# A sum over keys with its operands exchanged: softmax numerators as the moving side in fp32r parts, the output weight after the sum

## The chip, the cores and the metric

The kernel runs on one core of a Trainium2 chip. The metric is the device time of one execution in microseconds (us), here the median of three runs; less is better. The engines are PE (matrix products, with weight loads PEld beside them), DVE (vector), ACT (activations), POOL (GpSimd) and SP (here only DMA issues). SBUF is the working memory; the eight PSUM banks of 128 x 512 fp32, `bank[0]` to `bank[7]`, take what PE writes.

## The reference

Four batches of 512 tokens, 128 features. A time encoding plus a type embedding goes into four independent heads; each head is a chain of four layers on its own copy of x:

```
for each head h, each layer l:             # 4 x 4 = 16 pairs, on 4 batches: 64 units
    xn = layernorm(x, g, b)
    q, k, v = xn@wq + bq, xn@wk + bk, xn@wv + bv
    a = softmax(q k^T / sqrt(128), masked keys left out)
    x = x + (a v) @ wo + bo
h = layernorm(mean of the heads)
h = h + softmax(y y^T) y,   y = layernorm(h)
h = h + a mixture of 16 experts with a capacity, on layernorm(h)
```

All in fp32.

## The kernel before, in words

A unit is one (pair, batch): unit n is pair g = n // 4 and batch b = n % 4. The pairs run with the layer outermost, so pairs 0 to 3 are the first layer of the four heads. `X[:, h, b, :]` holds the residual of head h: tokens of a chunk on the partitions, four chunks of 128 features on the free axis.

The weights are folded per pair: wq, wk, the norm's scale and bias become one matrix (`g_hi`, `g_lo`), wv and wo become `wvo` (`fold_1`, `fold_2` on PE, `fold_matrix` and `weight_biases` on POOL, copies on ACT). For one unit then:

- DVE takes the row statistics (`row_stats`, L854 and L859), POOL makes `rstd` from them (`normaliser`, L1139 and L1142), DVE writes the normalised rows `z` with a 1 in column 0 (L902).
- PE turns z (`turn_z`, L390) into bank XB; ACT copies it twice, rounded to fp32r as `zh` (L659) and in full as `zT` (L660); DVE makes the rest `zl` (L891). An fp32 number is so carried as two fp32r parts, and a product takes three fp32r matmuls (high x high, high x low, low x high) in place of one fp32 matmul, which is recorded as two.
- PE forms the values, `zT` times `wvo` (`values`, L398); ACT copies them to `val` (L675), which has a column of ones at its end.
- PE projects z (`project`, L407 to L409) into bank TB; ACT writes `th` (L681), DVE `tl` (L896).
- A rough score in one fp32r matmul per query block (`rough_scores`, L382) gives the row maxima (`maxima` on DVE, L848), which are put into a row of TB (`inject`, L416; ACT L668).
- The full scores (`scores`, L356 to L358), three fp32r matmuls per key block, come with keys on the partitions; ACT takes the exponential (`exps`, L642) into `prob[kc]`.
- The sum over keys (`times_values`, L369) uses 128x128 blocks of `prob` as weights and `val` with its ones column as the moving side, in fp32; it gives the weighted values and the sum of the exponentials for queries on the partitions.
- DVE takes reciprocals (L877, L878) and adds to the residual (L885).

A step works on five units at once, as lists written out by hand in each engine's `step`: scores of unit n, sums of units n-1 and n, rough scores of n+1, turning, values and projection of n+2, z of n+3, statistics of n+4. Each engine carries its list out in order; semaphores join them. Units 4 to 59 run in a loop of four units, the rest is written out. In the last pair POOL adds the heads up (`head_sums`, L1155), and DVE norms the result (`heads_norm`, `encoder_output`, L950 to L974), which the last attention (L512 to L524) and the experts read. `attended` (L997 to L1000) ends the last attention of one batch.

## Time and profile before

| | us |
|---|---|
| median of 3 runs | 794.37 (793.99 to 794.63) |
| span of the profiled execution, first to last instruction | 791.8 |
| of it before the first full scores | 37.9 |
| of it after the scores of the last unit begin | 110.7 |
| granted TensorE clock, mean over the span | 1.000 |

The median stands 2.6 us above the span of the profiled execution; that part lies outside of the instructions. The views used below: the page's totals (busy time of each engine, its share of the span, instructions), the chain that ended last (followed back from the last instruction), the same chain piece by piece in order of time, windows (busy time of each engine in a stretch), lines (groups of instructions with the mean duration of one), and the timeline. A duration in the timeline reaches to the modelled end of an instruction, so pipelined neighbours overlap; a price per piece is read from start to start.

### The profile page before, as it was taken

The page shows a single profiled execution, that of the slowest core. Times are in us where ns is not written, and L with a number is a line of the kernel's source. Part 1 is how long each engine was busy: PE and PEld are TensorE (multiplying, and loading weights), DVE is VectorE, ACT ScalarE, POOL GpSimd, SP SyncE. Part 2 cuts the span into 40 slices and gives each one's busy share as a digit, 9 for nine tenths or more (in the row PEclk, how much of TensorE's full clock was granted, in tenths as well). Part 3 has the DMA queues.
Part 4 walks back from the last instruction along what each step waited for, and adds up shares of the span by engine and source line. Part 5 has one row for each costly group of instructions (what it writes and reads, how often), then busy time and mean ns, then how long its engine had stood idle before and what let it go on. Part 6 is the DMA issues. An engine that isn't in the chain of part 4 may idle for free.

```text
span 791.8 us, 17078 instructions
## 1 busy us (share of the span) xinstructions
PE 767.9 (97%) x5035; PEld 653.5 (83%) x5035; DVE 601.4 (76%) x2251; ACT 439.4 (55%) x783; POOL 141.6 (18%) x275
## 2 busy tenths in 40 slices
PE   4899999999999999999999999999999999989998
PEld 3688888888888888888888888888888888867886
DVE  7978777777777777777777777777777778886896
ACT  2365555555555555555556555555555555556752
POOL 4132211111111111111111111111111108131000
PEclk9999999999999999999999999999999999999999
DMA  6210000000000000000000000000000000000000
GB/s 195 87 47 14 2 15 0 13 0 13 0 13 0 13 0 13 0 13 0 13 0 13 0 13 0 13 0 10 3 1 13 0 0 1 1 1 1 15 20 20
DMA packets 14694, 11.49 MB, mean 15 GB/s; under 512 B 1648, under 2 KB 12464, under 8 KB 14512
## 3 DMA queue, kind: packets, MB, share of 16 engines
q1 hardware_dynamic: 14432, 10.71, 4.4%
q10 hardware_dynamic: 240, 0.52, 0.2%
q8 instruction: 11, 0.18, 0.1%
q14 instruction: 11, 0.09, 0.0%
HBM read 7.02 MB, written 1.05 MB: 10 GB/s over the span
## 4 chain that ended last, share of the span: by engine, by line
PE 89%; DVE 9%; issue 1%; POOL 1%; ACT 0%; DMA 0%; SPq 0%; DVEq 0%
PE bank L369 27%; PE bank L398 9%; PE bank L382 8%; PE bank L358 7%; PE bank L356 7%; PE bank L357 7%; PE bank L390 3%; PE bank L416 2%; PE bank L583 2%; PE bank L584 2%; PE bank L407 2%; PE bank L409 2%; PE bank L408 2%; PE bank L585 2%; PE bank L427 1%; DVE stats L854 1%
## 5 line engine op out<-in xcount | busy, mean ns | idle before, releaser
L369 PEld LDWEIGHTS bank<-val,prob 128*128 128x128 f32 x2048 | 257.9, 191 | 14.1 <-ACT prob L642 0.3
L848 DVE CUSTOM_DVE_ANT_0 bank<-bank,key_mask 128x512 f32<-128x512 f32 x256 | 173.9, 709 | 119.3 <-PE bank L382 119.0
L369 PE MATMUL bank<-val,prob 128*128 128x129 f32 x2048 | 259.3, 275 | 0.0
L642 ACT ACTIVATE prob<-bank,key_bias 128x512 f32<-128x512 f32 x256 | 175.9, 687 | 103.7 <-PE bank L358 94.6
L382 PE MATMUL bank<-zh,th 128*128 128x512 f32 x256 | 117.0, 487 | 1.5 <-ACT th L681 0.8
L356 PE MATMUL bank<-th,zh 128*128 128x512 f32 x256 | 108.8, 425 | 0.0
L681 ACT ACTIVATE th<-bank,some_key 128x512 fp32r<-128x512 f32 x64 | 44.0, 688 | 111.5 <-PE bank L409 111.5
L358 PE MATMUL bank<-th,zl 128*128 128x512 f32 x256 | 101.0, 395 | 0.0
L357 PE MATMUL bank<-tl,zh 128*128 128x512 f32 x256 | 100.6, 393 | 0.0
L1139 POOL TENSOR_TENSOR veps<-mv,eps_in 128x4 f32<-128x4 f32 x64 | 13.0, 203 | 461.4 <-DVE mv L859 461.4
L398 PE MATMUL bank<-wvo,zT 128*128 128x128 f32 x512 | 76.0, 293 | 1.2 <-ACT zT L660 1.2
L885 DVE SCALAR_TENSOR_TENSOR X<-bank,rsum,X 128x128 f32 (+1 forms) x240 | 67.6, 344 | 9.2 <-DVE rsum L878 5.1
L902 DVE TENSOR_SCALAR z<-X,mv,rstd 128x127 f32 (+1 forms) x256 | 74.2, 354 | 0.0
L398 PEld LDWEIGHTS bank<-wvo,zT 128*128 128x128 f32 x512 | 63.6, 195 | 9.1 <-ACT zT L660 1.6
L659 ACT CAST zh<-bank 128x512 fp32r<-128x512 f32 x64 | 37.6, 587 | 57.8 <-PE bank L390 57.8
L1142 POOL TENSOR_TENSOR rstd<-veps,half 128x4 f32<-128x4 f32 x64 | 65.5, 1023 | 6.1 <-POOL veps L1139 2.2
L382 PEld LDWEIGHTS bank<-zh,th 128*128 128x128 f32 x256 | 49.1, 192 | 15.6 <-DVE mcol L848 12.9
L358 PEld LDWEIGHTS bank<-th,zl 128*128 128x128 f32 x256 | 48.1, 188 | 11.1
L854 DVE BATCH_NORM_STATS2 stats<-X 128x6 f32 (+1 forms) x256 | 55.4, 280 | 0.1
L357 PEld LDWEIGHTS bank<-tl,zh 128*128 128x128 f32 x256 | 48.6, 190 | 7.2
L356 PEld LDWEIGHTS bank<-th,zh 128*128 128x128 f32 x256 | 48.7, 190 | 4.3
L896 DVE SCALAR_TENSOR_TENSOR tl<-bank,some_key,th 128x512 fp32r<-128x512 f32 x64 | 47.8, 746 | 5.7 <-ACT th L668 5.7
(163 smaller groups left out, 1043.0 us busy)
## 6 DMA issues: line engine op xcount, KB each, us to landing
X<-X SPq DMA_DIRECT2D x4, 768.0 KB, 3.8
mask_b<-in_mask_BS_i SPq DMA_DIRECT2D x1, 1024.0 KB, 4.5
w_raw<-in_L_tok_Wq SPq DMA_DIRECT2D x16, 64.0 KB
w_raw<-in_L_tok_Wk SPq DMA_DIRECT2D x16, 64.0 KB
w_raw<-in_L_tok_Wv SPq DMA_DIRECT2D x16, 64.0 KB
w_raw<-in_L_tok_Wo SPq DMA_DIRECT2D x16, 64.0 KB
out_h<-acc_out SPq DMA_DIRECT2D x16, 64.0 KB, 1.5
ids_b<-in_x ACTq DMA_DIRECT2D x1, 256.0 KB, 3.4
```

The costliest lines, as they stand in the source:

```text
L356: pe.matmul(o, zh[b][:, ks], th[b % 2][:, :], start=True, stop=False)
L357: pe.matmul(o, zh[b][:, ks], tl[b % 2][:, :], start=False, stop=False)
L358: pe.matmul(o, zl[b][:, ks], th[b % 2][:, :], start=False, stop=True).then_inc(sc_ready, 1)
L369: mm = pe.matmul(OB[c // 2][:, c % 2, :], prob[kc][:, c * P:(c + 1) * P], val[b][:, kc, :], start=(kc == 0 and c % 2 == 0), stop=(kc == NC ...
L382: pe.matmul(SA[c % 2][:, :], th[b % 2][:, c * P:(c + 1) * P], zh[b][:, :], start=True, stop=True).then_inc(sa_ready, 1)
L398: mm = pe.matmul(XB[:, c * P:(c + 1) * P], zT[b][:, c * P:(c + 1) * P], wvo[:, :], start=True, stop=True)
L642: act.activation(prob[kc][:, :], SC[kc % 2][:, :], ACT.Exp, bias=key_bias[:, b * NC + kc:b * NC + kc + 1]).then_inc(exp_done, 1)
L848: dve.tensor_tensor_reduce(out=sa, in0=sa, in1=key_mask[:, b, :], scale=1.0, scalar=-3e38, op0=ALU.add, op1=ALU.max, accum_out=mcol[:, c:c ...
L854: ins = dve.bn_stats(stats[i][:, c, :], x[:, c * P:(c + 1) * P])
L885: ins = dve.scalar_tensor_tensor(out=xs, in0=OB[c // 2][:, c % 2, 0:P], scalar=rsum[:, c:c + 1], in1=xs, op0=ALU.mult, op1=ALU.add)
L902: ins = dve.tensor_scalar(z[nxt3[1] % 2][:, c, 1:P], X[:, nxt3[0] % H, nxt3[1], c * P + 1:(c + 1) * P], mv[nxt3[1] % 2][:, c, 0:1], rstd[n ...
L1142: pool.tensor_tensor(rstd[i][:, :], veps[i][:, :], half[:, :], ALU.pow).then_inc(rstd_ready, 1)
```

## The change

The sum over keys is made transposed. Before, values were formed first and summed with `prob` as weights. Now the rows z themselves are the weights, in fp32r parts `rh` and `rl`, and the exponentials are the moving side, in parts `ph` and `pl`: for each of the four key blocks three fp32r matmuls of 128x512 accumulate into bank 6 (TT), features on the partitions, queries on the free axis (`sum_keys`). ACT copies the sum to `tsum`; PE multiplies it by `wvo` in fp32 into bank 7 (`output`), which brings the queries back onto the partitions. Because column 0 of z is 1, column 0 of the output is the sum of the exponentials, and the residual takes only columns 1 to 127, with column 0 of the weight subtracted beforehand (`output_weights` on POOL); a norm does not see the common shift that this leaves out. `values`, `times_values`, the copies `zT` and `val` and the one-row write of th (L668) go; t_low waits for the injected row and th instead.

The new work: ACT splits the exponentials (`exps_high`) and POOL makes the low part (`exps_low`); DVE splits the rows (`rows_high`, `rows_low`); z itself moves from DVE to ACT (`normal_z`, with `negmean` and `shift` from POOL's `z_factors`); `zl` is made from the bank and not from a copy (`z_low`). The first layer's z, the same for all heads, is made once per batch: `has_norm` is false for units 4 to 15, and `norm_of` counts the norms. The sums of unit n-1 stand in step n as a whole, the output and the update of the residual in step n+2 of its unit (before: n+1), and steps run to NU + 1 = 65. The heads are added up over the last three pairs (`head_sum`), the end's norms take their turns among POOL's subtractions (`norm_factors`). The loop is gone: all steps are written out in each engine's program. SP's loads are the same, one wait later (`wvo_ready`). Some buffers share memory, and set-up moves accordingly.

The diff, cut to its core (a removed function is shown by its first line; blank lines left out):

```diff
--- before.py
+++ after.py
...
+        TT = bank[6]
+        OT = bank[7][:, :].rearrange("p (c d) -> p c d", c=NC)
...
-        wvo = sb("wvo", [P, P])
+        wvo_raw = sb("wvo_raw", [P, P])
+        wvo = [sb(f"wvo{i}", [P, P]) for i in range(2)]
...
+        negmean = [sb(f"negmean{i}", [P, NC]) for i in range(2)]
+        shift = [sb(f"shift{i}", [P, NC]) for i in range(2)]
         z = [sb(f"z{i}", [P, NC, P]) for i in range(2)]
...
+        rh = [sb(f"rh{i}", [P, NC, P], F32R) for i in range(4)]
+        rl = [sb(f"rl{i}", [P, NC, P], F32R) for i in range(4)]
...
+        ph = [sb(f"ph{i}", [P, S], F32R) for i in range(NC)]
+        pl = [sb(f"pl{i}", [P, S], F32R) for i in range(NC)]
+        tsum = sb("tsum", [P, S])
...
+        def has_norm(u):
+            return 0 <= u < B or H * B <= u < NU
+        def norm_of(u):
+            return u % B if u < H * B else u - (H - 1) * B
...
+        STEPS = range(-4, NU + 2)
...
-                at_least(sp, w_ready, gw)
+                at_least(sp, wvo_ready, gw)
...
-            def times_values(u, kc):
...
             def turn_z(u):
-                g, b, n = u
-                at_least(pe, z_ready, n + 1)
-                at_least(pe, v_copied, n)
-                for c in range(NC):
-                    mm = pe.transpose(XB[:, c * P:(c + 1) * P], z[b % 2][:, c, :], ident)
+                pe.wait_ge(z_ready, norm_of(u) + 1)
+                at_least(pe, zlo_ready, norm_of(u))
...
-            def values(u):
...
             def project(u):
-                g, b, n = u
-                at_least(pe, zlo_ready, n + 1)
-                at_least(pe, tl_ready, n)
+                b = u % B
+                pe.wait_ge(g_ready, u // B + 1)
+                pe.wait_ge(zlo_ready, norm_of(u) + 1)
+                at_least(pe, tl_ready, u)
...
+            def sum_keys(u, kc):
+                b = u % B
+                pe.wait_ge(pl_ready, NC * u + kc + 1)
+                if kc == 0:
+                    pe.wait_ge(rows_split, norm_of(u) + 1)
+                    at_least(pe, tsum_ready, u)
+                    if u == 0:
+                        pe.wait_ge(x_ready, B)
+                pe.matmul(TT[:, :], rh[b][:, kc, :], ph[kc][:, :], start=(kc == 0), stop=False)
+                pe.matmul(TT[:, :], rl[b][:, kc, :], ph[kc][:, :], start=False, stop=False)
+                pe.matmul(TT[:, :], rh[b][:, kc, :], pl[kc][:, :], start=False, stop=(kc == NC - 1)).then_inc(av_done, 1)
+            def output(u):
+                pe.wait_ge(tsum_ready, u + 1)
+                pe.wait_ge(wvo_ready, u // B + 1)
+                at_least(pe, x_updated, u)
+                for c in range(NC):
+                    mm = pe.matmul(OT[:, c, :], tsum[:, c * P:(c + 1) * P], wvo[u // B % 2][:, :], start=True, stop=True)
+                mm.then_inc(out_ready, 1)
...
-            def step(g, j):
...
+            def step(n):
+                now, nxt, nxt2, last, last2 = n, n + 1, n + 2, n - 1, n - 2
+                if is_unit(now): scores(now, 0)
+                if is_unit(nxt): rough_scores(nxt, 0)
+                if is_unit(nxt): rough_scores(nxt, 1)
+                if pair_of(n, 3) is not None: fold_1(pair_of(n, 3), norms_to(nxt))
+                if pair_of(n, 2) is not None: fold_2(pair_of(n, 2), norms_to(nxt))
+                if is_unit(last2): output(last2)
+                if is_unit(last): sum_keys(last, 0)
+                if is_unit(nxt): rough_scores(nxt, 2)
+                if is_unit(now): scores(now, 1)
+                if is_unit(nxt): rough_scores(nxt, 3)
+                if is_unit(last): sum_keys(last, 1)
+                if has_norm(nxt2): turn_z(nxt2)
+                if n == NU - 2: turn_experts(0)
+                if n == NU - 1: turn_experts(1)
+                if is_unit(now): scores(now, 2)
+                if is_unit(nxt): inject(nxt)
+                if is_unit(last): sum_keys(last, 2)
+                if is_unit(now): scores(now, 3)
+                if is_unit(nxt2): project(nxt2)
+                if n == NU - 1: turn_experts(2)
+                if n == NU - 1: turn_experts(3)
+                if is_unit(last): sum_keys(last, 3)
...
+            def normal_z(u):
+                i = norm_of(u)
+                act.wait_ge(shift_done, i + 1)
+                at_least(act, zt_ready, i - 1)
+                at_least(act, rows_split, i - 1)
+                for c in range(NC):
+                    ins = act.activation(z[i % 2][:, c, 1:P], X[:, u // B % H, u % B, c * P + 1:(c + 1) * P], ACT.Identity,
+                                         scale=rstd[i % 2][:, c:c + 1], bias=shift[i % 2][:, c:c + 1])
+                ins.then_inc(z_ready, 1)
...
+            def exps_high(u, kc):
+                i = NC * u + kc
+                act.wait_ge(exp_done, i + 1)
+                at_least(act, av_done, i - NC + 1)
+                act.copy(ph[kc][:, :], prob[kc][:, :]).then_inc(ph_ready, 1)
+            def copy_sums(u):
+                act.wait_ge(av_done, NC * (u + 1))
+                at_least(act, out_ready, u)
+                act.copy(tsum[:, :], TT[:, :]).then_inc(tsum_ready, 1)
+            def step(n):
+                now, nxt2, nxt3, last = n, n + 2, n + 3, n - 1
+                if is_unit(now): exps(now, 0)
+                if is_unit(last): exps_high(last, 3)
+                if pair_of(n, 3) is not None: copy_fold_1(pair_of(n, 3))
+                if pair_of(n, 2) is not None: copy_fold_2(pair_of(n, 2))
+                if has_norm(nxt3): normal_z(nxt3)
+                if is_unit(now): exps(now, 1)
+                if is_unit(now): exps_high(now, 0)
+                if has_norm(nxt2): z_high(nxt2)
+                if n == NU - 2: experts_high(0)
+                if n == NU - 1: experts_high(1)
+                if is_unit(now): exps(now, 2)
+                if is_unit(now): exps_high(now, 1)
+                if is_unit(now): exps(now, 3)
+                if is_unit(nxt2): t_high(nxt2)
+                if n == NU - 1:
                     experts_high(2)
                     experts_high(3)
...
+                if is_unit(last): copy_sums(last)
+                if is_unit(now): exps_high(now, 2)
...
-                if nxt3:
-                    at_least(dve, rstd_ready, nxt3[2] + 1)
-                    at_least(dve, zt_ready, nxt3[2] - 1)
-                    for c in range(NC):
-                        ins = dve.tensor_scalar(z[nxt3[1] % 2][:, c, 1:P], X[:, nxt3[0] % H, nxt3[1], c * P + 1:(c + 1) * P],
-                                                mv[nxt3[1] % 2][:, c, 0:1], rstd[nxt3[1] % 2][:, c:c + 1],
...
+            def rows_high(u):
+                i = norm_of(u)
+                dve.wait_ge(z_ready, i + 1)
+                at_least(dve, av_done, NC * (u - B + 1))
+                dve.tensor_copy(rh[u % B][:, :, :], z[i % 2][:, :, :]).then_inc(rh_ready, 1)
+            def rows_low(u):
+                i = norm_of(u)
+                dve.wait_ge(rh_ready, i + 1)
+                dve.tensor_tensor(rl[u % B][:, :, :], z[i % 2][:, :, :], rh[u % B][:, :, :].bitcast(F32),
+                                  ALU.subtract).then_inc(rows_split, 1)
+            def z_low(u):
+                dve.wait_ge(zhi_ready, norm_of(u) + 1)
+                dve.tensor_tensor(zl[u % B][:, :], XB[:, :], zh[u % B][:, :].bitcast(F32), ALU.subtract).then_inc(zlo_ready, 1)
+            def t_low(u):
+                dve.wait_ge(inj_ready, u + 1)
+                dve.wait_ge(th_ready, u + 1)
+                dve.scalar_tensor_tensor(out=tl[u % 2][:, :], in0=TB[:, :], scalar=some_key[:, u % B:u % B + 1],
+                                         in1=th[u % 2][:, :].bitcast(F32), op0=ALU.mult, op1=ALU.subtract).then_inc(tl_ready, 1)
+            def update(u):
+                h, b = u // B % H, u % B
+                dve.wait_ge(out_ready, u + 1)
+                dve.reciprocal(rsum[:, :], OT[:, :, 0]).then_inc(rsum_ready, 1)
+                dve.wait_ge(rsum_ready, u + 1)
+                if u < H * B and h:
+                    dve.wait_ge(x_copied[b], 16)
+                if u >= NU - B:
+                    dve.wait_ge(summed, (H - 2) * B + b + 1)
+                for c in range(NC):
+                    s = slice(c * P + 1, (c + 1) * P)
+                    xs = h0[:, b, s] if u >= NU - B else X[:, h, b, s]
+                    ins = dve.scalar_tensor_tensor(out=xs, in0=OT[:, c, 1:P], scalar=rsum[:, c:c + 1], in1=xs,
+                                                   op0=ALU.mult, op1=ALU.add)
+                ins.then_inc(x_updated, 1)
+            def step(n):
+                nxt, nxt2, nxt3, nxt4, last2 = n + 1, n + 2, n + 3, n + 4, n - 2
+                if is_unit(nxt): maxima(nxt, 0)
+                if is_unit(nxt): maxima(nxt, 1)
+                if pair_of(n, 2) is not None: low_weights(pair_of(n, 2))
+                if is_unit(last2): update(last2)
+                if n == NU - 1: encoder_output(0)
+                if is_unit(nxt): maxima(nxt, 2)
+                if is_unit(nxt): maxima(nxt, 3)
+                if has_norm(nxt2): rows_high(nxt2)
+                if has_norm(nxt2): z_low(nxt2)
+                if n == NU - 2: experts_low(0)
+                if n == NU - 1: experts_low(1)
+                if is_unit(nxt): t_low(nxt)
+                if n < 0: embed(n + B)
+                if has_norm(nxt4): z_stats(nxt4)
+                if has_norm(nxt2): rows_low(nxt2)
+                if has_norm(nxt4): z_moments(nxt4)
+                if n == -4:
                     dve.wait_ge(turns_ready, 1)
...
-            def head_sums(b):
...
+            def output_weights(gw):
+                pool.wait_ge(wvo_copied, gw + 1)
+                pool.wait_ge(ld_w, 80 * (gw + 1))
+                pool.tensor_tensor(wvo_raw[0:1, :], wvo_raw[0:1, :], bo_row[:, :], ALU.add).then_inc(wvo_biased, 1)
+                pool.wait_ge(wvo_biased, gw + 1)
+                at_least(pool, out_ready, B * (gw - 1))
+                pool.tensor_scalar(wvo[gw % 2][:, 1:P], wvo_raw[:, 1:P], wvo_raw[:, 0:1], None, ALU.subtract).then_inc(wvo_ready, 1)
+            def z_factors(u):
+                i = norm_of(u)
+                m, v, r = mv[i % 2], veps[i % 2], rstd[i % 2]
+                pool.wait_ge(mv_ready, i + 1)
+                pool.tensor_tensor(v[:, :], m[:, :, 1], eps_in[:, :], ALU.add).then_inc(veps_ready, 1)
+                at_least(pool, z_ready, i - 1)
+                pool.tensor_scalar(negmean[i % 2][:, :], m[:, :, 0], -1.0, None, ALU.mult)
+                pool.wait_ge(veps_ready, i + 1)
+                pool.tensor_tensor(r[:, :], v[:, :], half[:, :], ALU.pow).then_inc(rstd_ready, 1)
+                pool.wait_ge(rstd_ready, i + 1)
+                pool.tensor_tensor(shift[i % 2][:, :], negmean[i % 2][:, :], r[:, :], ALU.mult).then_inc(shift_done, 1)
+            def exps_low(u, kc):
+                i = NC * u + kc
+                pool.wait_ge(ph_ready, i + 1)
+                pool.tensor_tensor(pl[kc][:, :], prob[kc][:, :], ph[kc][:, :].bitcast(F32), ALU.subtract).then_inc(pl_ready, 1)
+            def head_sum(k, b):
+                h = (3, 1, 2)[k]
+                pool.wait_ge(x_updated, NU - (4 - k) * B + b + 1)
+                if k:
+                    pool.wait_ge(summed, (k - 1) * B + b + 1)
+                pool.tensor_tensor(h0[:, b, :], h0[:, b, :] if k else X[:, 0, b, :], X[:, h, b, :], ALU.add).then_inc(summed, 1)
...
+            def norm_factors(n):
+                i = norm_of(NU) + n
+                pool.wait_ge(mv_ready, i + 1)
+                pool.tensor_tensor(veps[i % 2][:, :], mv[i % 2][:, :, 1], (eps_sum if NORMS[n][1] == "heads" else eps_in)[:, :],
+                                   ALU.add).then_inc(veps_ready, 1)
+                pool.wait_ge(veps_ready, i + 1)
+                pool.tensor_tensor(rstd[i % 2][:, :], veps[i % 2][:, :], half[:, :], ALU.pow).then_inc(rstd_ready, 1)
+            def step(n):
+                now, nxt3, last = n, n + 3, n - 1
+                if has_norm(nxt3): z_factors(nxt3)
+                if is_unit(last): exps_low(last, 2)
+                if n == NU: norm_factors(2)
+                if is_unit(last): exps_low(last, 3)
+                if n == NU - 1: norm_factors(0)
+                if pair_of(n, 4) is not None: fold_matrix(pair_of(n, 4))
+                if pair_of(n, 3) is not None: weight_biases(pair_of(n, 3))
+                if pair_of(n, 2) is not None: output_weights(pair_of(n, 2))
+                if 4 <= n < 8: expert_rows(n - 4)
+                if is_unit(now): exps_low(now, 0)
+                if n == NU - 1: norm_factors(1)
+                if is_unit(now): exps_low(now, 1)
+                if NU - 3 * B <= n < NU:
+                    head_sum((n - NU) // B + 3, n % B)
...
```

## Rows read from the trace of the kernel before

**Rows 1.** The page's totals: busy us, share of the span, instructions of each engine.

```profile
PE 767.9 (97%) x5035; PEld 653.5 (83%) x5035; DVE 601.4 (76%) x2251; ACT 439.4 (55%) x783; POOL 141.6 (18%) x275
```

**Rows 2.** The chain that ended last, share of the span by engine, by line.

```profile
PE 89%; DVE 9%; issue 1%; POOL 1%; ACT 0%; DMA 0%; SPq 0%; DVEq 0%
PE bank L369 27%; PE bank L398 9%; PE bank L382 8%; PE bank L358 7%; PE bank L356 7%; PE bank L357 7%; PE bank L390 3%; PE bank L416 2%; PE bank L583 2%; PE bank L584 2%; PE bank L407 2%; PE bank L409 2%; PE bank L408 2%; PE bank L585 2%; PE bank L427 1%; DVE stats L854 1%
```

**Rows 3.** Windows, four steady units: stretch, length, busy us of each engine (instructions).

```profile
381.61:422.57 40.96, 40.96 (x280) 35.38 (x279) 30.54 (x115) 23.42 (x40) 6.23 (x14) 1.00 0.02 6
```

**Rows 4.** The chain piece by piece, one steady unit: start us, us, what.

```profile
401.98 1.09 PE bank L398 x8
...
406.24 0.23 PE bank L356
...
406.94 0.89 PE bank L369 x8
407.83 0.24 PE bank L382
408.07 0.44 PE bank L390 x4
...
409.63 0.61 PE bank L382 x2
...
411.93 1.09 PE bank L398 x8
```

**Rows 5.** Lines, ACT: line, tiles, shapes, count, busy us, mean ns of one.

```profile
L642 ACT ACTIVATE prob<-bank,key_bias 128x512 f32<-128x512 f32 x256 | 175.9, 687 | 103.7 <-PE bank L358 94.6
...
L668 ACT ACTIVATE th<-bank,some_key 1x512 fp32r<-1x512 f32 x64 | 42.4, 663 | 2.5 <-PE bank L416 2.5
...
L659 ACT CAST zh<-bank 128x512 fp32r<-128x512 f32 x64 | 37.6, 587 | 57.8 <-PE bank L390 57.8
...
L627 ACT ACTIVATE wave<-h,half_pi 128x256 f32<-128x256 f32 x4 | 2.0, 503 | 0.0
```

**Rows 6.** Timeline, ACT at the end; DVE and POOL in a steady unit: start us, us.

```profile
711.41 1.64 ACT L693 ACTIVATE x<-h,shift_of,factor_of 128x127 f32<-128x127 f32 x4 [1.01 <-DVE shift_of L956]
...
405.05 0.86 DVE L854 BATCH_NORM_STATS2 stats<-X 128x6 f32 x4
...
406.52 0.20 POOL L1139 TENSOR_TENSOR veps<-mv,eps_in 128x4 f32<-128x4 f32 x1 [8.64 <-DVE mv L859]
...
406.80 1.01 POOL L1142 TENSOR_TENSOR rstd<-veps,half 128x4 f32<-128x4 f32 x1
```

**Rows 7.** Timeline, DVE and POOL before and during POOL's head sums.

```profile
648.67 0.68 DVE L891 TENSOR_TENSOR zl<-zT,zh 128x512 fp32r<-128x512 f32 x1
...
649.93 1.11 DVE L902 TENSOR_SCALAR z<-X,mv,rstd 128x127 f32 x4
...
658.37 1.10 DVE L891 TENSOR_TENSOR zl<-zT,zh 128x512 fp32r<-128x512 f32 x1
...
659.00 2.97 POOL L1155 TENSOR_TENSOR h<-h,X 128x512 f32<-128x512 f32 x2
...
659.40 0.74 DVE L896 SCALAR_TENSOR_TENSOR tl<-bank,some_key,th 128x512 fp32r<-128x512 f32 x1
...
660.06 4.59 DVE L902 TENSOR_SCALAR z<-X,mv,rstd 128x127 f32<-128x127 f32 x4
...
661.93 1.29 POOL L1155 TENSOR_TENSOR h<-X 128x512 f32<-128x512 f32 x1
...
663.23 1.42 DVE L902 TENSOR_SCALAR z<-X,mv,rstd 128x127 f32<-128x127 f32 x1
```

**Rows 8.** Timeline, the end of the units on DVE and PE.

```profile
678.11 1.13 DVE L885 SCALAR_TENSOR_TENSOR h<-bank,rsum,h 128x128 f32<-128x128 f32 x4
...
681.13 0.19 PEld L356 LDWEIGHTS bank<-th,zh 128*128 128x128 f32 x1
...
703.64 0.14 DVE L997 RECIPROCAL rsum<-bank 128x2 f32<-128x2 f32 x1
```

501 lines of the change are left out of this document (182 added, 319 removed).

## The prediction

> **What bounds the kernel now.** I read the page's totals first: PE is busy 97 % of the span, DVE 76 %, ACT 55 %, POOL 18 % [rows 1]. A busy PE need not be the bound, so the chain that ended last comes next: 89 % of it lies on PE, and its largest line, 27 %, is L369, the sum over keys that this change replaces [rows 2]. The windows view of four steady units shows PE never idle in 40.96 us, with DVE busy 30.54, ACT 23.42 and POOL 6.23; per unit that is 10.24 us, of which DVE fills 7.64, ACT 5.86, POOL 1.56 [rows 3]. So in the unit loop PE sets the pace and the others have room, POOL by far the most. The chain, cut fine, gives the price of each PE piece by start-to-start time [rows 4]: a 128x512 fp32r matmul 0.23, one key block of L369 (four fp32 products, eight records) 0.89, the values product (L398) 1.09, the transposes of one unit (L390) 0.44. A unit without weight folding takes 9.95 us (401.98 to 411.93); 0.14 of it is the pair of rough scores that waits for a maximum (0.61 for two, against 0.24 for one that does not wait).
>
> **The change part by part, PE.** Sum over keys: four blocks at 0.89 = 3.56 become twelve fp32r matmuls at 0.23 = 2.76, so 0.80 less per unit, 51 us over 64 units. The new shape is that of the scores in every operand, so I take their price; the bounds are 0.22 (L357: 7 % of the span over 256 records [rows 2]) and 0.24. Output weight: L398 leaves (1.09) and a product of the same shape comes, fp32 128x128 times 128x128, four to a unit: nothing. Norms shared: units 4 to 15 take no new z, so twelve times 0.44 = 5 us leave PE. The unit without folding should then need 9.95 - 0.80 = 9.15, or 9.01 if the 0.14 stall goes too, which gives up to 9 us more over 64 units.
>
> **The other engines have to fit under 9.15 us** (9.44 with folding averaged in). ACT loses the zT and val copies (0.59 each) and the one-row write of th (0.66); it gains four copies of the exponentials, the normalisation of z and one copy of the sums. No row shows a 128x512 copy from SBUF on ACT; it lies between the PSUM copy, 0.59, and the 0.69 of an activation with a bias operand, and twice the 128x256 one from SBUF (0.50) would be an upper end of 1.0 [rows 5]. I take 0.60. The normalisation has a row of its shape, 1.64 for four [rows 6]. ACT: 5.86 - 1.84 + 2.40 + 1.64 + 0.59 = 8.65. That fits, narrowly, and durations overstate it; at the upper end of 1.0 it would be 10.2 and ACT the bound. DVE loses z (1.11) and one reciprocal, and gains rows_high (a one-input copy, about 0.4, between 0.3 and 0.7) and rows_low (0.68, the price of zl): 7.64 - 1.25 + 1.1 = 7.5. POOL gains four two-input subtractions of 128x512. Its nearest row is the head sum: two of them in 2.97 while DVE is in the way, 1.29 alone; I take 1.33 with the gap [rows 7]. With 0.2 each for negmean and shift and about 0.25 per unit for output_weights: 1.56 + 5.32 + 0.65 = 7.5. That it writes fp32r has no row; of the two in 2.97 one is then at least 1.5, about 1.6 if the other takes 1.33. The twelve last pairs of head sum and subtraction come to about 9 us a step and more where a fold matrix falls in: 2 us in all.
>
> **The stall that I expect: POOL against DVE.** While POOL ran head sums without a break, z on DVE took 4.59 us instead of 1.11 and zl 1.10 instead of 0.68, while tl, which reads a bank, kept its 0.74 [rows 7]. The pieces of z follow the ends of POOL's instructions: 661.93 + 1.29 = 663.22, and the next piece begins at 663.23. The changed kernel moves z off DVE and makes zl read the bank, so those two are safe; but rows_high and rows_low read SBUF alone, and POOL is now busy most of the step. Following the orders from the start of a step: the maxima of key blocks 2 and 3 end near 5.4 us, rows_high comes next, and POOL begins exps_low(now,0) near 5.3. If POOL is first, rows_high waits for the rest of it, about 1.2 us. Behind it on DVE stand z_low and t_low, and PE's project, due near 7.7, waits for both. z_low can't start before 6.4 anyway (transpose, then z_high), so the first 0.5 is free and up to 0.7 reaches PE. If DVE is first, nothing does. The two are within my error, so I take half: 0.3 per step for 52 steps, 15 us; ends 0 and 40 (0.75 each). rows_low, behind z_stats, has about 0.5 of slack in the loop t_low, z_moments, z_factors, normal_z, z_high, z_low, t_low, which sums to some 8.6 us: statistics, rows_low and moments 1.9, z_factors 1.8, normal_z 1.6, an exponential, a copy and z_high 1.8, z_low and t_low 1.4 [rows 5 to 7].
> The Trainium skill says the same of these ports (SBUF — State Buffer, section Who interferes with whom): whichever starts first holds the shared pair for the whole instruction and the other is blocked, also where DVE has two SBUF inputs. By that rule both new DVE instructions stand behind a subtraction in every step, which is the second rival below.
>
> **The drain.** update(u) moves from step u+1 to u+2, and the norms of the encoder's output with it. Before, DVE runs without a pause that matters from update(61) at 678.11 to the first attention sum at 703.64, and scores(63) begin on PE at 681.13: 22.5 us from there [rows 8]. After, update(61) comes some 2.2 us into step 63, 5 us later against the scores. In the chain behind it POOL's rstd now stands between subtractions: norm_factors(1) blocks exps_low(63,1) until the first row of outputs is normed (about 10.6), then two subtractions and a head sum (4.0) precede norm_factors(2); each encoder_output meets a running subtraction once (about 1.2). And update(63) stands behind encoder_output(2), while the first tail_values waits for it, where PE worked beside it before. I arrive at 38 us from scores(63) to the first attention sum: 15 more, ends 7 and 19.
>
> **The start.** The first z waits for output_weights(0) (about 1.0), two small POOL operations (0.4) and a normalisation 0.5 longer, while the values product (1.09) no longer stands on PE: +1, ends -1 and +3. Written-out programs: nothing, since the chain gives issue 1 % over looped and written-out parts alike [rows 2]; ends -4 and +4. The extra DMAs: none; load_pair waits for wvo_ready instead of w_ready, more than two steps ahead of its use.
>
> **Sum,** against the profiled 791.8: -51 -5 -9 +15 (port) +2 (last pairs) +15 (drain) +1 (start) -1 (the 4.59 us z) = 758.8. The runs' median is 2.6 above the span, so 761.
>
> **Rivals.** (1) POOL becomes the bound: if its subtraction into fp32r costs clearly more than the head sum. The step must lose 33 us over some 60 steps to come out level, 0.55 over 9.74 (9.44 and the port's 0.3); POOL then holds 10.3, and with 2.2 of other work and 0.7 of waiting for DVE that is 1.85 us a subtraction. At 2.0 the step is 10.9 and the time about 830. For it: no row writes fp32r on POOL; against: 1.3 to 1.6 in every row of that size. (2) Both rows_high and rows_low wait for most of a subtraction: 0.75 and 0.8 on PE's path, steps of 10.6: 761 - 15 + 52 x 1.4 = about 819. For it: [rows 7]; against: rows_low comes when POOL should wait for the moments. At half of it, about 785. (3) The new waits are all hidden and the drain overlaps more: 761 - 15 - 8 = 738. (4) ACT's copies from SBUF cost 1.0, steps of 10.2: 761 + 52 x 0.46 = about 785, the upper end of the range. (5) The new sums cost PE as much as the old, so that the change doesn't do what it says: 0.30 each, 812; a fp32r row at 0.23 with the same shapes speaks against it.
>
> **How the numbers follow.** The forecast, PE-bound with small stalls, 742 to 784: 0.66. Rival 3 below 742: 0.10. Rival 2: 0.10, half of it still under 793. Rival 4: 0.03, faster. Rivals 1 and 5: 0.08 and 0.03, slower. No change is within 0.2 %, 1.6 us, about what a measurement of this kernel can tell: 0.02. Faster 0.66 + 0.10 + 0.05 + 0.03 = 0.84; slower 0.05 + 0.08 + 0.03 = 0.16, of which and of the 0.84 the 0.02 is taken: 0.83, 0.02, 0.15. The range is 740 to 786: below it lies half of rival 3, above it most of the slower cases.
>
> **What would show it.** The key sums at 0.23 us per record and PE still busy over 93 % in the steady units, with 9.3 to 9.7 us per unit without folding. On DVE, rows_high alternating between about 0.4 and over 1.0. PE's waits under project, for tl or zlo. POOL's subtraction at 1.3 to 1.4. From the last scores to the first attention sum 30 to 40 us. The prediction is wrong if POOL or ACT is busy over 95 % in the steady units, if PE's idle per step exceeds 1 us, or if the key sums start more than 0.25 apart.

## The result, and the profile after

The changed kernel takes 748.16 us (median of 4 runs, 746.31 to 749.62) against 794.34 (793.99 to 794.63) for the kernel before, run beside it: ratio 0.9416, 95% interval 0.9401 to 0.9431, 46 us less. The prediction was 761 with 740 to 786 as its range. The profiled execution has a span of 744.5 us against 791.8.

First the page of the changed kernel: totals of each engine (as [rows 1]) and the chain that ended last by engine and by line (as [rows 2]); its last line ends there on the page too.

```profile
PE 707.7 (95%) x3703; PEld 563.2 (76%) x3707; DVE 575.5 (77%) x1916; ACT 566.1 (76%) x1107; POOL 495.2 (67%) x643
...
PE 88%; DVE 5%; POOL 3%; ACT 2%; issue 1%; DMA 0%; SPq 0%; DVEq 0%; POOLq 0%; ACTq 0%
PE bank L399 9%; PE bank L369 8%; PE bank L387 8%; PE bank L389 8%; PE bank L401 8%; PE bank L388 8%; PE bank L400 8%; PE bank L408 7%; PE bank L349 3%; PE bank L376 3%; PE bank L358 2%; PE bank L566 2%; PE bank L359 2%; PE bank L567 2%; PE
```

PE is still the bound: the key sums, once one line with 27 % of the span, are now the lines L399 to L401 with 25 % of a shorter one. ACT rose from 55 to 76 % and POOL from 18 to 67 %, and the chain hardly runs over them. The windows view of four steady units answers to [rows 3]; the second line is a stretch near the end, for later.

```profile
303.75:340.92 37.17, 37.17 (x201) 30.04 (x200) 31.16 (x102) 32.96 (x64) 29.35 (x41) 1.00 0.03 8
...
630.00:645.00 15.00, 7.75 (x22) 5.34 (x24) 12.46 (x50) 2.71 (x6) 8.18 (x10) 0.56 0.00 0
```

Four units take 37.17 us instead of 40.96, and PE is busy in all of it: 0.95 us less a unit. Per unit DVE fills 7.8, ACT 8.2, POOL 7.3 of 9.29. A unit without folding takes 9.01, the prediction's figure for the case that the stall of the rough scores goes too: the pair of them that took 0.61 now takes 0.47. Where the time came from and went is read by dividing both executions at three marks: the first scores, the last unit's first scores, the first attention sum (for the last two [rows 8] has the marks before; the last two after are in the timeline of the drain, below, and the first is here).

```profile
38.94 0.63 PE L387 MATMUL bank<-th,zh 128*128 128x512 f32 x1
```

| stretch | before | after | change | the prediction's terms |
|---|---|---|---|---|
| start to scores(0) | 37.9 | 38.9 | +1.1 | +1 |
| scores(0) to scores(63) | 643.2 | 578.5 | -64.8 | -51 -5 -9 +15 +2 -1 = -49 |
| scores(63) to first attention sum | 22.5 | 39.1 | +16.6 | +15 |
| the rest | 88.2 | 88.0 | -0.2 | 0 |
| span | 791.8 | 744.5 | -47.3 | -33 |

Every line but the second is within 2 us; the table does not separate the terms within a line. The second is off by 15.8, and without its +15, the port stall, it reads -64. The timeline of a step (DVE, POOL and PE lines of one query, others left out) shows the place where it should be.

```profile
302.43 0.40 PE L387 MATMUL bank<-th,zh 128*128 128x512 f32 x1
...
305.07 0.48 PE L399 MATMUL bank<-ph,rh 128*128 128x512 f32 x1
...
305.39 0.40 PE L400 MATMUL bank<-ph,rl 128*128 128x512 f32 x1
...
305.62 0.39 PE L401 MATMUL bank<-pl,rh 128*128 128x512 f32 x1
...
305.86 0.39 PE L369 MATMUL bank<-zh,th 128*128 128x512 f32 x1
...
307.86 0.42 DVE L885 CAST rh<-z 128x512 fp32r<-128x512 f32 x1
...
308.25 1.28 POOL L1194 TENSOR_TENSOR pl<-prob,ph 128x512 fp32r<-128x512 f32 x1 [0.87 <-ACT ph L656]
...
308.95 0.69 DVE L895 TENSOR_TENSOR zl<-bank,zh 128x512 fp32r<-128x512 f32 x1 [0.67 <-ACT zh L634]
...
309.56 0.74 DVE L900 SCALAR_TENSOR_TENSOR tl<-bank,some_key,th 128x512 fp32r<-128x512 f32 x1
...
310.30 1.30 POOL L1194 TENSOR_TENSOR pl<-prob,ph 128x512 fp32r<-128x512 f32 x1 [0.78 <-ACT ph L656]
...
310.72 0.39 PE L358 MATMUL bank<-zh,g_hi 128*128 128x512 f32 x1
...
311.00 1.15 DVE L890 TENSOR_TENSOR rl<-z,rh 128x512 fp32r<-128x512 f32 x1
```

The key sums stand 0.23 apart, start to start (305.39, 305.62, 305.86); the first, behind a product of another shape, takes 0.32 (305.07 to 305.39), as a score in that place does. rows_high (L885) begins 5.43 us into the step, as predicted, but POOL's exps_low(now,0) (L1194) begins at 5.82, not near 5.3: DVE is first and takes 0.42. Then z_low (L895) waits 0.67 for zh, and t_low (L900) ends 0.42 before project (L358) needs it. In a step without folding DVE is first by 0.24 and waits 0.52 for zh:

```profile
326.47 0.42 DVE L885 CAST rh<-z 128x512 fp32r<-128x512 f32 x1
...
326.71 1.32 POOL L1194 TENSOR_TENSOR pl<-prob,ph 128x512 fp32r<-128x512 f32 x1 [0.58 <-ACT ph L656]
```

The steps repeat in groups of four, with the weight folds; of the other two in a group, DVE is first by 0.19 in one, and in the other POOL begins 1.0 later. Over the run rows_high takes 0.42 to 0.50 in 45 of 52 cases; the other seven, 0.51 to 0.79, stand in the last pairs, where POOL adds the heads up and PE still has no pause. rows_low (L890) does stand behind a subtraction, 1.15 instead of 0.67, and nothing waits for it.

### The profile page after: what moved, and what is told of

The parts are those of the page before. It is cut to its first block, busy times and chain, and to the rows that moved or that the text cites. A ratio compares the mean times of both kernels' runs of the same rounds, so it can differ in the third digit from the quotient of the medians.

```text
span 744.5 us, 12755 instructions
## 1 busy us (share of the span) xinstructions
PE 707.7 (95%) x3703; PEld 563.2 (76%) x3707; DVE 575.5 (77%) x1916; ACT 566.1 (76%) x1107; POOL 495.2 (67%) x643
## 4 chain that ended last, share of the span: by engine, by line
PE 88%; DVE 5%; POOL 3%; ACT 2%; issue 1%; DMA 0%; SPq 0%; DVEq 0%; POOLq 0%; ACTq 0%
PE bank L399 9%; PE bank L369 8%; PE bank L387 8%; PE bank L389 8%; PE bank L401 8%; PE bank L388 8%; PE bank L400 8%; PE bank L408 7%; PE bank L349 3%; PE bank L376 3%; PE bank L358 2%; PE bank L566 2%; PE bank L359 2%; PE bank L567 2%; PE bank L360 2%; PE bank L568 2%
## 5 line engine op out<-in xcount | busy, mean ns | idle before, releaser
L1194 POOL TENSOR_TENSOR pl<-prob,ph 128x512 fp32r<-128x512 f32 x256 | 330.2, 1302 | 77.0 <-ACT ph L656 76.7
L656 ACT CAST ph<-prob 128x512 fp32r<-128x512 f32 x256 | 157.4, 615 | 0.0
L399 PE MATMUL bank<-ph,rh 128*128 128x512 f32 x256 | 113.8, 445 | 4.7 <-POOL pl L1194 4.7
L401 PE MATMUL bank<-pl,rh 128*128 128x512 f32 x256 | 101.4, 396 | 0.0
L400 PE MATMUL bank<-ph,rl 128*128 128x512 f32 x256 | 101.1, 395 | 0.0
L628 ACT ACTIVATE z<-X,shift,rstd 128x127 f32<-128x127 f32 x208 | 86.0, 493 | 6.4 <-POOL shift L1189 6.1
L408 PE MATMUL bank<-wvo,tsum 128*128 128x128 f32 x512 | 68.7, 278 | 4.0 <-DVE h L915 3.3
L408 PEld LDWEIGHTS bank<-wvo,tsum 128*128 128x128 f32 x512 | 65.5, 194 | 8.4 <-issue 4.0
L915 DVE SCALAR_TENSOR_TENSOR X<-bank,rsum,X 128x127 f32<-128x127 f32 x240 | 67.3, 342 | 2.1
L399 PEld LDWEIGHTS bank<-ph,rh 128*128 128x128 f32 x256 | 48.4, 189 | 19.1 <-POOL pl L1194 6.3
L890 DVE TENSOR_TENSOR rl<-z,rh 128x512 fp32r<-128x512 f32 x52 | 58.8, 1131 | 0.0
L895 DVE TENSOR_TENSOR zl<-bank,zh 128x512 fp32r<-128x512 f32 x52 | 36.0, 692 | 28.1 <-ACT zh L634 28.1
L401 PEld LDWEIGHTS bank<-pl,rh 128*128 128x128 f32 x256 | 48.4, 189 | 11.4
```

Source lines behind the costliest of these rows:

```text
L399: pe.matmul(TT[:, :], rh[b][:, kc, :], ph[kc][:, :], start=(kc == 0), stop=False)
L400: pe.matmul(TT[:, :], rl[b][:, kc, :], ph[kc][:, :], start=False, stop=False)
L401: pe.matmul(TT[:, :], rh[b][:, kc, :], pl[kc][:, :], start=False, stop=(kc == NC - 1)).then_inc(av_done, 1)
L408: mm = pe.matmul(OT[:, c, :], tsum[:, c * P:(c + 1) * P], wvo[u // B % 2][:, :], start=True, stop=True)
L656: act.copy(ph[kc][:, :], prob[kc][:, :]).then_inc(ph_ready, 1)
L1194: pool.tensor_tensor(pl[kc][:, :], prob[kc][:, :], ph[kc][:, :].bitcast(F32), ALU.subtract).then_inc(pl_ready, 1)
```

## The experiments

Each was run beside the kernel before; the changed kernel itself, run again with the first three below, gave 746.72 us (ratio 0.9417, 0.9402 to 0.9431), which was expected so: 

> The changed kernel as it is, beside the next three on the same chip, as the zero of their differences: 746 to 750 us.

 Differences below are against it, by the ratios times 794.5 or, for the first three, also by the medians.

**Norms of the first layer not shared.** has_norm is true for every unit, and norm_of(u) is u:

```diff
-            return 0 <= u < B or H * B <= u < NU
+            return is_unit(u)
...
-            return u % B if u < H * B else u - (H - 1) * B
+            return u
```

> Every unit makes its own z again, so that units 4 to 15 turn a z on PE and split its rows on DVE. Theory (PE bounds these steps): the twelve units go from 8.58 to 9.01 us, 12 x 0.43 = +5 us over the changed kernel, about 753. Rival 1 (the freed PE time had been filled by waits): 0 to +2 us. Rival 2 (DVE's and POOL's work for the twelve norms also reaches PE's path, as the port stall was expected to): 12 x 0.7 = 8 us and more on top, +13 us or more.

Measured 751.95 us, ratio 0.9468 (0.9455 to 0.9481): 4.1 us by the ratios, 5.2 by the medians. The units in question take 9.01 us instead of 8.59. The -5 stands, and rival 2 of this run falls: DVE's 0.42 and 1.15 for twelve more splits cost nothing on PE.

**Key sums without the split.** The transposed sum with fp32 operands, prob doubled, ph, pl, rl and their instructions gone:

```diff
-                pe.matmul(TT[:, :], rh[b][:, kc, :], ph[kc][:, :], start=(kc == 0), stop=False)
-                pe.matmul(TT[:, :], rl[b][:, kc, :], ph[kc][:, :], start=False, stop=False)
-                pe.matmul(TT[:, :], rh[b][:, kc, :], pl[kc][:, :], start=False, stop=(kc == NC - 1)).then_inc(av_done, 1)
+                pe.matmul(TT[:, :], rh[b][:, kc, :], prob[NC * (u % 2) + kc][:, :], start=(kc == 0), stop=(kc == NC - 1)).then_inc(av_done, 1)
```

> The transposed sum over keys with fp32 operands instead of three products of fp32r parts: one fp32 128x512 product (two records, 0.43 us each as in the pairs of the tail's scores) for each key block; no rounded copies on ACT, no subtractions on POOL, no rows_low on DVE. Theory (the gain is PE time): a key block goes from 0.69 to 0.86, 4 x 0.17 = 0.68 us a unit, 64 units, +43 us: about 791, the time before the change. Rival (the fp32r parts load ACT, POOL and DVE so that their waits cost part of what PE gained): under 775.

Measured 784.04 us, ratio 0.9871 (0.9856 to 0.9886), 36 to 37 us more where 43 were expected. The timeline of its PE prices a block by the row behind it:

```profile
314.60 1.02 PE L396 MATMUL bank<-prob,rh 128*128 128x512 f32 x2
315.46 0.60 PE L346 MATMUL bank<-K,z 128*128 128x128 f32 x4
```

0.86 a block, a unit without folding in 9.70, four units in 39.86 instead of 37.17: 0.67 a unit, as expected. From first to last scores that makes +40.3; the drain gives 2.2 back. So all of the change but the fp32r parts brings 10 us of the 46, and the parts, with the work that they put on ACT, POOL and DVE, bring the rest. The rival's waits are not there: it needed less than 775. What fp32r parts would bring with the operands in their old places was not run.

**POOL before DVE at rows_high.** Two lines of ACT change places, so that POOL's first subtraction starts earlier:

```diff
-                if is_unit(now): exps(now, 1)
-                if is_unit(now): exps_high(now, 0)
+                if is_unit(now): exps_high(now, 0)
+                if is_unit(now): exps(now, 1)
```

> ACT makes the first rounded exponentials before the second exponential, so that POOL's exps_low(now,0) starts about 0.25 us before rows_high on DVE instead of 0.4 after it. The computation is the same. Both theories expect rows_high at 1.0 to 1.6 us in most steps instead of 0.42. The prediction's theory: 0.75 us of it reaches PE in each of 52 steps, +39 us, about 787. The rival, after the trace of the changed kernel: 0.54 of DVE's wait for zh and 0.42 between the end of t_low and project, 0.96 in all, take it up: 0 to 0.2 a step, 0 to +10 us, 748 to 758, with the wait for zh gone.

Measured 749.24 us, ratio 0.9433 (0.9420 to 0.9446): 1.3 us more by the ratios, 2.5 by the medians, at the edge of what can be told. rows_high took 0.42 to 1.22, median 0.61, and over 1.0 in 21 of 52 steps, in the loop in two of each four; "most steps" was expected. The timeline of a step in which it did, and the transposes of this step and of the one four units on:

```profile
323.40 3.81 POOL L1194 TENSOR_TENSOR pl<-prob,ph 128x512 fp32r<-128x512 f32 x3
...
325.97 0.60 PE L349 MATMUL bank<-K,z 128*128 128x128 f32 x4
...
326.28 1.21 DVE L885 CAST rh<-z 128x512 fp32r<-128x512 f32 x1
...
327.41 0.68 DVE L895 TENSOR_TENSOR zl<-bank,zh 128x512 fp32r<-128x512 f32 x1
...
363.12 0.60 PE L349 MATMUL bank<-K,z 128*128 128x128 f32 x4
```

The copy ends shortly after POOL's third subtraction does (327.21), and z_low starts at once, 1.44 us behind the start of the transposes where it was 1.25 in the changed kernel: most of the wait went into the wait for zh, which is gone, and t_low still ends 0.25 before project. Four units take 37.15 us (325.97 to 363.12) against 37.17, and from the first scores to those of unit 63 the kernel takes 578.6 against 578.5. So the stall that the prediction described can be made, and at this size it is free, whoever starts first; the 1.3 to 2.5 us lie in the drain, 40.8 instead of 39.1. The Trainium skill (SBUF — State Buffer, section Who interferes with whom) has it that the order of issue decides who is blocked. The trace agrees, 0.42 to 0.53 with DVE first and 1.04 to 1.22 with POOL first outside of the head sums; what it costs PE is the trace's to say.

**The stall made longer.** One more copy of z on DVE, into a spare tile, right behind rows_high:

```diff
+                at_least(dve, spare_done, i)
+                dve.tensor_copy(spare[:, :, :], z[i % 2][:, :, :]).then_inc(spare_done, 1)
```

> One more copy of z on DVE (0.42 us, SBUF alone, into a spare tile) right behind rows_high, where it meets POOL's exps_low(now,0) that began 0.4 us after rows_high; z_low, t_low and project stand behind it. All theories: the copy ends when POOL does, near 7.1 us after the step's start, z_low begins there, 0.65 later than now. The prediction's step (the first 0.5 us of waiting free, the rest reaches PE): 0.7 a step, +36 us, about 784. The trace of the changed kernel (0.54 for zh and 0.42 behind t_low free): 0 to 0.25 a step, 0 to +13 us, 748 to 761.

Measured 762.51 us, ratio 0.9595 (0.9582 to 0.9608): 14 us more, just above the upper end of the second theory (+13, 761) and far from the first. Its timeline, one step, with the transposes of this step and of the one four units on, then PE's waits for tl (us in total, times, longest):

```profile
324.31 0.60 PE L351 MATMUL bank<-K,z 128*128 128x128 f32 x4
...
324.75 0.51 DVE L887 CAST rh<-z 128x512 fp32r<-128x512 f32 x1
...
324.95 1.45 POOL L1198 TENSOR_TENSOR pl<-prob,ph 128x512 fp32r<-128x512 f32 x1
...
325.18 1.50 DVE L889 CAST spare<-z 128x512 fp32r<-128x512 f32 x1
...
326.60 0.68 DVE L899 TENSOR_TENSOR zl<-bank,zh 128x512 fp32r<-128x512 f32 x1
...
328.08 0.47 PE L360 MATMUL bank<-zh,g_hi 128*128 128x512 f32 x1 [0.59 <-DVE tl L904]
...
362.90 0.60 PE L351 MATMUL bank<-K,z 128*128 128x128 f32 x4
```

```profile
PE bank L360 <- DVE tl L904: 13.3, 25, 1.6
```

Held up to POOL's end (326.40), the copy takes 1.50; zh was there at 325.54, so z_low is 1.0 late, 0.42 of it is free behind t_low, and PE waits 0.59. PE waits for tl 25 times in the run, 13.3 us in all, against twice and 3.1 us in the changed kernel. Two steps of each four stall. A wait is counted from the modelled end of the matmul before it; by start times four units take 38.59 us instead of 37.17, which is 0.71 for each step that stalls. This is the prediction's +15 in mechanism and place, at its price of 0.7 a stalled step. The changed kernel lacks it because DVE starts first, and would have 0.94 (0.52 and 0.42) free behind it if it did not: the run above had POOL first and lost nothing. My expectation had z_low 0.65 late and was too small in this.

**POOL's room.** One and two subtractions of each unit made twice, the first time into a spare tile (kc 3; kc 1 and 3):

```diff
+                if kc in (1, 3):
+                    at_least(pool, spare_done, spares[0])
+                    spares[0] += 1
+                    pool.tensor_tensor(spare[:, :], prob[kc][:, :], ph[kc][:, :].bitcast(F32), ALU.subtract).then_inc(spare_done, 1)
```

One: 

> One subtraction of 128x512 in each unit made twice on POOL, the first time into a spare tile: 1.3 us more a unit. Theory (POOL, about 7.2 of 9.29 us busy, has 2 us of room in the steps without head sums): nothing there, and in the last twelve units, where POOL is busy 57 of 60 us, up to 1.2 us each: +3 to +16 us, 751 to 764. Rival (any delay of a subtraction reaches the key sums): +0.6 a unit and more, over 786.

Two: 

> Two subtractions of each unit made twice: 2.6 us more, as if each subtraction cost 0.65 more, near the point (0.55) from which the first rival of the prediction takes the whole gain. Theory: POOL is then the bound at 9.8 to 10.6 us a step, and about 12 in the last twelve units: 794 to 840. If the ports and waits cost less than the prediction put into that point: 775 to 794.

With one, 758.66 us, ratio 0.9551 (0.9537 to 0.9566), 11 us more: PE stays busy in all of 200 to 500 us and loses 1.0 of the 40 behind that and 5.3 of the 60 from 540 on, where the head sums are. With two, 815.08 us, ratio 1.0263 (1.0247 to 1.0278), slower than before. Its windows, and waits on PE and ACT:

```profile
200.00:500.00 300.00, 275.44 (x1425) 212.85 (x1424) 249.85 (x725) 231.26 (x456) 295.18 (x347) 1.00 0.03 7
```

```profile
PE bank L360 <- DVE tl L902: 45.3, 47, 1.6
PE bank L401 <- POOL pl L1200: 12.1, 7, 5.9
```

```profile
ACT z L630 <- POOL shift L1191: 88.4, 50, 3.5
```

POOL is busy in 295 of 300 us. PE waits mostly for DVE's tl and little for POOL's pl (12.1 us, 4.7 in the changed kernel). The way from one to the other is the norm: ACT's z waits for POOL's shift, DVE's z_low for ACT's zh, PE for tl, so that the profile puts the cost of a full POOL on its neighbour. One more operation is 0.33 a subtraction, two are 0.65; on the straight line between the two runs the time before (794.5) lies at 0.53. That is an estimate from two points of a time that does not rise evenly. The prediction's first rival had that point at 1.85, 0.55 above the measured 1.30: real, and near in its price, but not the case.

**z back on DVE.** The normalisation as four operations of SBUF alone, behind update:

```diff
+                    ins = dve.tensor_scalar(z[i % 2][:, c, 1:P], X[:, u // B % H, u % B, c * P + 1:(c + 1) * P],
+                                            mv[i % 2][:, c, 0:1], rstd[i % 2][:, c:c + 1], ALU.subtract, ALU.mult)
...
                 if is_unit(last2): update(last2)
+                if has_norm(nxt3): normal_z(nxt3)
```

> The normalisation of z back on DVE, as four operations of SBUF alone behind update; nothing else changed. By busy time alone: DVE 7.8 + 1.1 = 8.9 us of a 9.3 us step, with update's wait still before it. Theory (POOL and DVE keep each other out, as before the change under the head sums, where z took 4.59): each of the four pieces can wait up to 1.3 us for a subtraction, z takes 2 to 4 us, DVE becomes the bound at 10 to 12 us a step: 790 to 900 us. Rival (no such contention): z at 1.11, 0 to 0.4 us a step, 748 to 770.

Measured 790.43 us, ratio 0.9941 (0.9926 to 0.9956): in the range, but the reason falls. z took 1.1 to 1.55 up to the head sums, not 2 to 4 (1.2 to 2.97 in them); POOL has pauses there. The waits on PE name what it was:

```profile
PE bank L376 <- DVE mcol L854: 27.8, 41, 2.1
```

z stands ahead of the maxima of key blocks 2 and 3, and inject waits for these. What the ports alone would cost z is left open by this placement.

**The drain, four orders.** The first three are a change on POOL, one on DVE, and both. On POOL, norm_factors(0) goes ahead of exps_low(62,3), norm_factors(1) ahead of exps_low(63,3) and norm_factors(2) behind it; on DVE, encoder_output(1) goes behind update(63), and the norms before and behind it move a step with it. The DVE part:

```diff
                 if n == NU - 1:
+                    pass
+                if n == NU:
                     attention_rows(0)
                     heads_norm(1)
                     attention_square(0)
+                if n == NU + 1:
                     encoder_output(1)
-                if n == NU:
                     attention_rows(1)
                     heads_norm(2)
                     attention_square(1)
                     encoder_output(2)
-                if n == NU + 1:
                     heads_norm(3)
```

and POOL's:

```diff
-                if n == NU: norm_factors(2)
+                if n == NU - 1: norm_factors(0)
+                if n == NU: norm_factors(1)
                 if is_unit(last): exps_low(last, 3)
-                if n == NU - 1: norm_factors(0)
...
-                if n == NU - 1: norm_factors(1)
...
-            for n in range(3, len(NORMS)):
+            for n in range(2, len(NORMS)):
```

POOL's alone: 

> The drain, POOL's order alone: the factors of the output's norms no longer stand before POOL's last subtractions; norm_factors(0) goes between exps_low(62,2) and exps_low(62,3), norm_factors(1) between exps_low(63,2) and exps_low(63,3), norm_factors(2) behind that. Theory (both orders make the drain's 16 us): the last key sum starts at about 630.5 instead of 635.4, but update(62) stays behind encoder_output(1), and update(63) behind encoder_output(2): first attention sum 2 to 4 us earlier, 744 to 746. Rival (POOL's order is all of it): 8 to 12 us earlier.

DVE's alone: 

> The drain, DVE's order alone: encoder_output(1) goes behind update(63), so that update(62) and update(63) stand behind no normalisation but the first. Theory: the last key sum still ends at about 637, since POOL's subtraction of unit 63 waits for norm_factors(1); output(63) and update(63) then follow at once, and the first tail values start near 642 instead of 649: 5 to 7 us earlier, 741 to 743. Rival (DVE's order only moves the wait to POOL's rows): 0 to 2 us.

Both: 

> Both orders of the drain. Theory: the last key sum at 630.5, update(63) done at about 634.5, first tail values near 637, first attention sum 644 to 648 instead of 656.5; PE pauses less and its matmuls there keep 0.23 instead of 0.42: 8 to 12 us earlier, 736 to 740, faster than both kernels. Rival (the norms of batches 1 to 3, now later on DVE, hold the tail up instead): 0 to 4 us earlier.

The fourth is both, with the last head sum a step earlier, the one before it moved ahead in its step, and norm_factors(1) behind exps_low(63,3). Against the kernel with both orders that is:

```diff
-                if n == NU: norm_factors(1)
                 if is_unit(last): exps_low(last, 3)
+                if n == NU: norm_factors(1)
...
+                if n == NU - 2: head_sum(2, 2)
                 if is_unit(now): exps_low(now, 0)
                 if is_unit(now): exps_low(now, 1)
                 if NU - 3 * B <= n < NU:
-                    head_sum((n - NU) // B + 3, n % B)
+                    if n < NU - 2: head_sum((n - NU) // B + 3, n % B)
+                    elif n == NU - 2: head_sum(2, 3)
```

> Both orders of the drain, with POOL's last head sums moved up a step, one of them into its 1.2 us pause before the first subtraction of unit 62, and norm_factors(1) behind exps_low(63,3). Theory: in the kernel with both orders POOL ran five operations without a pause beside the first normalisation of the output, which took 5.1 us instead of 2.0, and the last key sum waited 3.4 us for norm_factors(1); with one operation fewer there and no such wait the last key sum starts near 630 instead of 633.5, first attention sum near 649 instead of 652: 2 to 4 us below that kernel, 738 to 740. Rival (the norms of the output now come later and take it back): 742 to 744.

| order | us | ratio (95%) | scores(63) to first attention sum |
|---|---|---|---|
| changed kernel | 746.72 | 0.9417 (0.9402 to 0.9431) | 39.1 |
| POOL's | 747.95 | 0.9419 (0.9406 to 0.9432) | 39.9 |
| DVE's | 744.82 | 0.9372 (0.9359 to 0.9385) | 37.4 |
| both | 742.43 | 0.9345 (0.9333 to 0.9358) | 34.2 |
| both, head sums earlier | 738.40 | 0.9297 (0.9285 to 0.9310) | 30.5 |

The first three missed their expectations, the last met its own. The timeline of the changed kernel in this stretch, some lines of PE, DVE and POOL with the idle time of the engine before each:

```profile
617.40 0.40 PE L387 MATMUL bank<-th,zh 128*128 128x512 f32 x1
...
622.67 2.02 DVE L984 TENSOR_SCALAR h<-h,mv,rstd 128x128 f32<-128x128 f32 x4 [1.90 <-POOL rstd L1219]
...
627.54 0.20 POOL L1216 TENSOR_TENSOR veps<-mv,eps_in 128x4 f32<-128x4 f32 x1 [3.71 <-DVE mv L868]
...
630.12 0.50 PE L399 MATMUL bank<-ph,rh 128*128 128x512 f32 x1 [1.98 <-POOL pl L1194]
...
635.43 0.80 PE L399 MATMUL bank<-ph,rh 128*128 128x512 f32 x1 [1.20 <-POOL pl L1194]
...
639.10 1.12 DVE L915 SCALAR_TENSOR_TENSOR h<-bank,rsum,h 128x127 f32<-128x127 f32 x4
...
640.37 2.05 PE L408 MATMUL bank<-wvo,tsum 128*128 128x128 f32 x8 [3.29 <-DVE h L915]
...
647.75 1.12 DVE L915 SCALAR_TENSOR_TENSOR h<-bank,rsum,h 128x127 f32<-128x127 f32 x4
...
656.52 0.17 DVE L1031 RECIPROCAL rsum<-bank 128x2 f32<-128x2 f32 x1 [6.33 <-PE bank L495]
```

All the waits of the prediction's drain are here: POOL stands 3.71 us in norm_factors(1) with exps_low(63,1) behind it, PE waits for pl, and output(63) waits 3.29 for update(62), behind encoder_output(1). Taking the waits on POOL away gave nothing: PE's last key sum starts 2.4 us earlier (633.06), but update(62) still stands behind encoder_output(1), and the first normalisation takes 3.98 instead of 2.02, since the pauses on POOL had let DVE through; PE then waits 6.78 for update(62) instead of 3.29. The same timeline of the kernel with both orders:

```profile
621.81 3.91 POOL L1195 TENSOR_TENSOR pl<-prob,ph 128x512 fp32r<-128x512 f32 x3
...
621.95 5.09 DVE L985 TENSOR_SCALAR h<-h,mv,rstd 128x128 f32<-128x128 f32 x4 [0.67 <-POOL rstd L1220]
...
625.68 1.28 POOL L1203 TENSOR_TENSOR h<-h,X 128x512 f32<-128x512 f32 x1
...
633.45 0.50 PE L399 MATMUL bank<-ph,rh 128*128 128x512 f32 x1 [3.41 <-POOL pl L1195]
...
635.10 2.07 PE L408 MATMUL bank<-wvo,tsum 128*128 128x128 f32 x8 [0.68 <-ACT tsum L661]
```

Beside four POOL operations without a pause the normalisation takes 5.09 and ends (627.04) when the last of them does (626.96): the 4.59 of z in [rows 7] over again. In the last order one operation fewer stands there (4.12), and the last key sum comes 3.6 us earlier, in its timeline:

```profile
629.83 0.51 PE L399 MATMUL bank<-ph,rh 128*128 128x512 f32 x1
...
631.48 1.16 PE L408 MATMUL bank<-wvo,tsum 128*128 128x128 f32 x8 [0.68 <-ACT tsum L661]
```

That kernel is the fastest of all, 738.40 us, and beats the kernel before and the changed one.

## Why the prediction was right, and where it was not

**PE's share** was right. Key sums 0.80, and 0.14 for the stall of the rough scores, make 0.94 a unit; the windows show 0.95. The shared norms were run by themselves: 4 to 5 us against 5. That the key sums gain by their fp32r parts, once they are transposed, was tested by itself: 0.67 of the 0.80 a unit.

**The other engines' rows** were priced well: POOL's subtraction 1.30 (1.33 expected), ACT's copy 0.615 (0.60), rows_high 0.42 (0.4). The busy time per unit came to 8.2 on ACT and 7.3 on POOL, a little under the 8.65 and 7.5, and to 7.8 on DVE, a little over its 7.5.

**The step that failed is the port term,** +15 with ends 0 and 40; it measured 0. Its price was right for a stall that comes through, 0.7 in the text and 0.71 in the run that forced one. Two readings were wrong. The slack: of the free time only z_high was counted, 0.5, not the 0.42 behind t_low, and the wait itself came to 0.8 (1.22 less 0.42) where the text had 1.2; the run with POOL first shows that this alone makes the term nothing. The timing: "POOL begins exps_low(now,0) near 5.3" was 5.8, since ACT makes the second exponential ahead of the first rounded copy, and DVE is first in the steady steps, by 0.19 to 0.39 where the two meet. Taking half of two cases "within my error" was a guess at a share; here it was none of the steady steps, and two of each four in the runs that put POOL first or made the copy longer. "rows_high alternating" came only with POOL first, and the sign of 9.3 to 9.7 us per unit without folding missed (9.01) for the same reason. The forecast was 13 us too high, and this term is that, within 2 us.

The text's second rival has both new instructions stand behind a subtraction in every step; only the one that starts second is held up, and rows_high was first. That rival adds 0.75 and 0.8 and then reckons with 1.4; with 1.55 it would be some 827, which changes nothing in the argument. That rows_low would wait and be hidden by about 0.5 of slack was right: 0.47 of wait, PE without a pause.

**The drain** was right in size (+16.6 against +15) and in its waits, with one link unnamed: PE's clock. So the agreement in size is in part luck. From 630 to 645 us, after PE's pauses for pl, the granted clock is 0.56 (second windows line above), most of it at the lower of its two levels, 1.2 GHz: the eight products of L408 take 2.05 instead of 1.16. In the other orders it is 0.58 (POOL's), 0.58 (DVE's) and 0.66 (both) over the same 15 us, in the fastest 1.00. How much of the 8.6 us between the drains (39.1 and 30.5) is the clock's and how much the waits' was not separated.

**The last pairs, the start, the 4.59 us z**: +2, +1, -1 are inside what the three marks show (+1.1 for the start). The written-out programs, put at nothing, were not run by themselves; the table leaves them about 1 us. The rivals: the third (waits hidden, drain shorter) came half true, in the waits; the first and the second were tried and are there, the first by estimate 0.53 us a subtraction away, the second, for rows_high, one more copy away; the fourth and fifth fell with the rows.

## What to carry to other kernels

When two engines can keep each other out of SBUF, decide from the order of the queues which one starts first, to a tenth of a microsecond if the margin is that small, and do it for each kind of step that the loop has. Then count all the slack up to the engine that bounds the kernel: here rows_high could wait 0.8 us for nothing, while a copy that held z_low up by 1.0 beyond the point where it could have begun cost 0.7 a step. Work that moves from a full engine to empty ones pays in the loop and is paid for where the loop ends, since the chain there runs over all of them in turn. A pause of an engine that looks like waste can be what lets its neighbour through; shorten the queue there before you close the pause.

## What the runs showed of the hardware that was not expected

A copy of DVE that met a running subtraction of POOL ended some 0.3 us after it, however short it was itself (0.42 became 1.06 to 1.50), and four normalisations in a row beside four POOL operations took 5.09 us instead of 1.11. Where a busy POOL bounded the step (two subtractions doubled), 45 us of PE's waits were put down to DVE and 12 to POOL. And a PE that had paused for 2.0 and 1.5 us ran the matmuls behind that at 0.42 start to start instead of 0.23, and went on so to about 649; in the fastest order, with pauses of 0.5 to 0.8 us and a later one of 3.1, the granted clock stayed at 1.00.
